# State-space scan in groups of 16 features by 8 states, two groups to each copy of the time step

## The chip, the core and the metric

One core of a Trainium2 chip runs the whole program in one launch. The metric is the device time in microseconds. The core has five engines that work side by side and meet only at semaphores: TensorE (PE; its weight loads are listed as PEld), VectorE (DVE), ScalarE (ACT), GpSimd (POOL) and SyncE (SP), which here issues nearly all transfers. Sixteen transfer engines move the data.

## The reference, cut to what matters

Two layers. The first (attention over heads within each token, and a gated feed-forward block) is not touched apart from a change of places in memory. The second is a Mamba mixer, in parallel with a mixture of experts (MoE) of 8 routed experts, top 2, and one shared, whose result is added. With 8 batches, T = 512 time steps, DI = 256 features and N = 16 states:

```
dt = softplus(dt_r @ dt_proj_w + dt_proj_b)
A = -exp(A_log)
def step(hst, inp):
    dt_t, B_t, C_t, u_t = inp
    dA = exp(dt_t[..., None] * A)                        # batch, DI, N
    dBu = dt_t[..., None] * B_t[:, None, :] * u_t[..., None]
    hst = dA * hst + dBu
    y = einsum('bdn,bn->bd', hst, C_t)
    return hst, y
_, ys = lax.scan(step, h0, xs)                           # over time
y = (ys + u * D) * silu(z)
return y @ out_proj_w
```

## The kernel before

**Groups.** A batch has 256 x 16 = 4096 rows (feature, state) of 512 time steps. They are worked in 32 groups of 128 partitions, 8 features by 16 states each. `order` lists them: s is the half of the features, i the place within a block of 32 features, j one of four blocks. The 32 steps of the loop (k) of a batch each carry one group and, at fixed steps, the other work, on every engine in the order in which the code lists it; no engine reorders.

**One group.** TensorE multiplies dt times u (split in three bf16 parts, `block_in`) with the constant `spread`, so that each feature's row stands in all its partitions (`spread_du`, L2044, into one of two buffers `p_du`). VectorE multiplies by B (`inject`, L1928) and scans along time (`scan`, L1937): h = decay * h + input, into one of NA = 12 buffers `hs`. ScalarE has made the decay before, exp(dt * A), three groups ahead (`decay`, L1832). GpSimd multiplies two groups at a time by C (`times_c`, L1694), and TensorE sums over the states with the constant `gather` (`gather_y`, L2058) into `p_y`.

**The copies of the time step.** The exponential needs dt of each feature in all its partitions. dt is stored to DRAM (`dt_rows`) and read back by SP with a broadcast, 1 MB at a time, for four groups (i fixed, j = 0 to 3); the exponential then works in place. Copy n goes to one of four homes (`home`, `quad`): `decays0`, `decays1`, a part of `slots`, and a part of `y_xr`, later another part of `slots`:

```
rows = dt_d[b % 2, s, 8 * i:8 * i + 8].unsqueeze(1).to_broadcast([8, N, 4 * T])
sp.dma_start(home(n), rows).then_inc(decays_in[quad(n)].sem, 16)
```

`load_decays` first waits until the scans of the copy that had that home are done, and until dt is stored. SP issues copies at steps 2, 6, 10, 14, 18 (the last five of the batch) and 22, 26, 30 (the first three of the next). `decay` of every fourth group waits for its copy.

In the first layer, `qb` is loaded in a like manner, four copies of 1 MB together (L421), each from 8 rows to 16 heads with the heads outermost: `to_broadcast([H, DH, 4 * T])`, H = 16.

**The MoE.** Its work is planned in units: one of the shared expert at step 4 of a batch and four pairs of token tiles at 12, 18, 24, 30, in batches 1 to 6 (24 pairs in all). For a unit at step g: TensorE's `gate` (tile t at step g + t; L2079 shared, L2086 routed), ScalarE's Silu (`gate`, L1846, at g + 1 into `sg`; for g = 12 at 14), TensorE's `up` (g + 3, g + 4; L2094, L2097), VectorE's `half` (g + 4, L1957: `hid` = up * `sg`), TensorE's `down` (g + 6, g + 7; L2109, L2117), ScalarE's `weigh`. ScalarE's Silu waits for `half` of the unit before, and `half` waits for `down` of the unit before. SP loads the rows of the tokens of a pair (`load_rows`), and at steps 4, 10, 16, 22 its weights, both experts at once, into one of three places for a pair (`load_weights`).

**The preparation of the next batch** is spread over the same steps: Silus at 5, x_proj (TensorE) at 8, dt_proj at 10 and 12, softplus on ScalarE and VectorE from 11 to 16 (`dt_in`, `exp_z`, `one_more`, `log_in`, `softplus_cut`, `softplus_end`), dt and dt times u on GpSimd at 17 and 19 (`steps`), their parts on ScalarE and VectorE at 19 to 26, the store of dt at 18 and 20, the stacking of the parts by SP at 21 to 27. B and C of the next batch are read back to all partitions at 16 (`repeat_bc`).

## Time and profile before

| | us |
|---|---|
| three runs: median, lowest, highest | 1220.29, 1201.12, 1225.29 |
| the profiled execution: time | 1207.66 |
| its span, first to last instruction | 1205.9 |
| the first scan of the second layer starts | 482.59 |

A time of a view is in us from the start of the span. "Busy" is the time in which an engine works; "idle before" is the time in which it stood ahead of these instructions, and the releaser is the instruction or transfer whose end let it go. A share of the transfer engines is the mean of the sixteen, and the clock is the share of TensorE's full 2.4 GHz that was granted.

### The profile page before, as it was taken

What the parts mean: (1) busy time and instruction counts of PE and PEld (TensorE: products, weight loads), DVE (VectorE), ACT (ScalarE), POOL (GpSimd) and SP (SyncE); (2) the same over time, 40 slices, a digit from 0 to 9 for tenths busy, and PEclk for the clock granted to TensorE, in tenths of its full rate; (3) what the DMA queues carried; (4) which work ended last, traced back from release to release, by engine and by line L of the source; (5) the groups of instructions that cost most, each with busy time, mean ns of one, the idle gap of its engine ahead of it and who ended that gap; (6) DMA issues with size and microseconds to landing.
All of it is one profiled execution on the core that took longest, in us unless ns stands there. A gap on an engine that the chain in (4) does not pass through costs nothing. (4 is left out here: it accounts for less than half of the span.)

```text
span 1205.9 us, 12240 instructions
## 1 busy us (share of the span) xinstructions
PE 858.3 (71%) x3584; PEld 411.2 (34%) x3584; DVE 930.2 (77%) x1253; ACT 524.0 (43%) x760; POOL 607.0 (50%) x358
## 2 busy tenths in 40 slices
PE   3667878878787856577568777787677777764554
PEld 0123333333343323244335434345434434421111
DVE  3467887878977453899757968969968969989896
ACT  0012223123122512465467567675576666762330
POOL 1021031122112470458647746548857857769986
PEclk9569788799896877689789979888979979875765
DMA  4886746667370252766775766776876776656661
GB/s 129 209 178 153 186 138 158 175 149 192 100 171 12 59 162 68 159 160 180 194 196 173 201 176 190 189 186 185 192 202 179 182 207 188 208 127 131 152 131 32
DMA packets 101055, 191.75 MB, mean 159 GB/s; under 512 B 12379, under 2 KB 66332, under 8 KB 88572
## 3 DMA queue, kind: packets, MB, share of 16 engines
q1 hardware_dynamic: 89724, 182.54, 57.4%
q0 software_dynamic: 11264, 8.43, 4.1%
q8 instruction: 29, 0.48, 0.2%
q14 instruction: 38, 0.31, 0.1%
HBM read 146.54 MB, written 31.80 MB: 148 GB/s over the span
## 5 line engine op out<-in xcount | busy, mean ns | idle before, releaser
L1694 POOL TENSOR_TENSOR hs<-hs,c_rep 128x1024 f32<-128x1024 f32 x123 | 310.6, 2525 | 160.4 <-DVE hs L1937 159.0
L2044 PE MATMUL p_s_du<-block_in,spread 96*128 96x512 bf16 x256 | 112.7, 444 | 163.1 <-DVE hs L1937 159.9
L1928 DVE TENSOR_TENSOR p_s_du<-p_s_du,b_rep 128x512 f32<-128x512 f32 x256 | 174.3, 681 | 19.3 <-PE p_s_du L2044 19.3
L1937 DVE TENSOR_TENSOR_SCAN hs<-decays,p_s_du 128x512 f32<-128x512 f32 x132 | 161.1, 1221 | 13.9 <-DVE p_s_du L1928 0.5
L1937 DVE TENSOR_TENSOR_SCAN hs<-slots,p_s_du 128x512 f32<-128x512 f32 x100 | 122.1, 1221 | 11.1 <-ACT slots L1832 0.8
L804 DVE TENSOR_TENSOR value_prod<-p_eb_y_acc,v 128x512 f32<-128x512 f32 x128 | 84.0, 684 | 55.9 <-PE p_eb_y_acc L1111 45.2
L1832 ACT ACTIVATE decays<-decays,a_neg 128x512 f32<-128x512 f32 x132 | 91.6, 717 | 71.8 <-DMA decays<-dt_rows 64.1
L2044 PEld LDWEIGHTS p_s_du<-block_in,spread 96*128 96x128 bf16 x256 | 25.7, 101 | 283.5 <-DVE hs L1937 238.5
L1728 POOL DMA_INDIRECT y_xr<-moe_sums,position x64 | 106.2, 1659 | 13.9 <-issue 8.3
L515 POOL TENSOR_TENSOR sc<-ex,ex_part 128x1024 f32<-128x1024 f32 x8 | 17.0, 2130 | 172.9 <-ACT ex_part L621 172.9
L2058 PE MATMUL p_eb_y_acc<-hs,gather 128*32 128x512 f32 x512 | 87.6, 764 | 6.9 <-POOL hs L1694 4.3
L1832 ACT ACTIVATE slots<-slots,a_neg 128x512 f32<-128x512 f32 x100 | 67.3, 716 | 55.7 <-DMA slots<-dt_rows 55.5
L1957 DVE SCALAR_TENSOR_TENSOR y_hid<-p_a_gu,sg 128x1024 f32<-128x1024 f32 (+1 forms) x32 | 37.7, 1178 | 58.3 <-PE p_a_gu L2094 42.1
L780 DVE TENSOR_TENSOR score_prod<-qb,p_k_misc 128x2048 f32<-128x2048 f32 x32 | 72.4, 2282 | 12.3 <-issue 6.9
L532 POOL TENSOR_TENSOR root<-var,half 128x8 f32<-128x8 f32 x8 | 13.2, 1648 | 96.4 <-DVE var L853 96.4
L2016 PE MATMUL p_k_misc<-y_ht,wtap 128*128 128x512 f32 x112 | 56.9, 613 | 4.6 <-ACT conv L1797 4.6
L2097 PE MATMUL p_a_gu<-xgt,wm 128*128 128x256 f32 x184 | 49.0, 389 | 13.8 <-ACT sg L1846 13.8
L1846 ACT ACTIVATE sg<-p_a_gu 128x1024 f32<-128x1024 f32 (+1 forms) x32 | 31.9, 998 | 58.9 <-PE p_a_gu L2086 50.9
L2117 PEld LDWEIGHTS p_acc_o<-wm,y_hid 128*128 128x128 f32 x368 | 54.2, 211 | 8.9 <-issue 6.2
L2086 PE MATMUL p_a_gu<-xgt,wm 128*128 128x256 f32 x184 | 53.0, 414 | 4.9 <-issue 4.9
L1075 PE MATMUL p_s_du<-score_prod,sum_d 128*32 128x512 f32 x256 | 48.0, 832 | 11.9 <-DVE score_prod L780 11.9
L1111 PE MATMUL p_eb_y_acc<-stack,over_d 96*128 96x512 bf16 x128 | 46.3, 422 | 11.4 <-DVE value_prod L804 7.8
(191 smaller groups left out, 1713.6 us busy)
## 6 DMA issues: line engine op xcount, KB each, us to landing
decays<-dt_rows SPq DMA_DIRECT2D x33, 1024.0 KB
qb<-rq_rows SPq DMA_DIRECT2D x32, 1024.0 KB, 13.5
slots<-dt_rows SPq DMA_DIRECT2D x25, 1024.0 KB
wm<-in_wmoe SPq DMA_DIRECT2D x48, 384.0 KB
moe_rows<-zeros SPq DMA_DIRECT2D x8, 774.0 KB, 6.1
stack<-ex_part SPq DMA_DIRECT2D x96, 64.0 KB
block_in<-y_part SPq DMA_DIRECT2D x192, 32.0 KB
y_xr<-dt_rows SPq DMA_DIRECT2D x6, 1024.0 KB
```

Source lines behind the costliest of these rows:

```text
L780: nc.vector.tensor_tensor(score_prod[:, i % 2], qb[:, i], p_k[:].unsqueeze(1).to_broadcast([128, 4, T]), ALU.mult)\
L804: nc.vector.tensor_tensor(value_prod[:, n % NP], p_eb[:, n % 2], v[:, b % NV], ALU.mult).then_inc(weighed.sem, 1)
L1694: nc.gpsimd.tensor_tensor(hs[:, n:n + 2], hs[:, n:n + 2], c_rep[p][:].unsqueeze(1).to_broadcast([128, 2, T]), ALU.mult)\
L1728: nc.gpsimd.indirect_dma_start(xr[:, b - 1, t], None, moe["sums"][grp], bass.IndirectOffsetOnAxis(ap=position[:, grp, kk, TT * i + t:TT * ...
L1832: nc.scalar.activation(decay_of, decay_of, ACT.Exp, scale=a_neg[:, g:g + 1]).then_inc(da_done.sem, 1)
L1928: nc.vector.tensor_tensor(p_du[:, k % 2], p_du[:, k % 2], b_rep[p][:], ALU.mult).then_inc(dbu_done.sem, 1)
L1937: nc.vector.tensor_tensor_scan(hs[:, n % NA], home(8 * (b - 1) + k // 4)[:, bass.ts(j, T)], p_du[:, k % 2], 0.0, ALU.mult, ALU.add).then_i ...
L2016: ins = nc.tensor.matmul(bank(b, U0 + n)[:, :], wtap[:, k, bass.ts(n, 128)], ht[:, b % 2, k:k + T], start=(k == 0), stop=(k == CONV - 1))
L2044: nc.tensor.matmul(p_du[:, k % 2], spread[:, i], block_in[:, (2 * b + s) % NB, j], start=True, stop=True).then_inc(du_full.sem, 1)
L2058: ins = nc.tensor.matmul(p_y[32 * j:32 * j + 32], w["gather"][:, i], hs[:, (GROUPS * (b - 1) + k) % NA], start=(i == 0), stop=(i == 3))
L2086: ins = nc.tensor.matmul(p_gu[:, t, bass.ts(f, 256)], wm[:, j % NR, t, bass.ts(f, 128)], xgt[:, j % 2, t], start=True, stop=True)
L2117: ins = nc.tensor.matmul(p_o[:, bass.ts(2 * t + i, 128)], hid[:, t, 256 * f + 128 * i:256 * f + 128 * i + 128], wm[:, j % NR, t, 2 * FF1 + ...
```

## The change

A group now has 16 features (DH2) by 8 states (NH). Two groups, of the lower and the upper half of the states (h = 0, 1), need the same copy of the time step, so a copy of 16 rows serves eight groups and a batch needs four. The exponential of h = 0 writes elsewhere (`first_half`, in batch 1 the scan's own buffer `hs`), that of h = 1 in place. There are three homes for copies (`steps_of`), and copies are issued at steps 1 and 9 (the last two of the batch) and 22 and 26 (the first two of the next). `b_rep` and `c_rep` hold both halves of the states, 512 KB each instead of 256. ScalarE has a wait at every eighth group for scans that free `first_half`. The first three exponentials of batch 1 move from the end of the first layer's ScalarE program to behind the wait for its last x1.

Places in memory are shuffled to make room: `hid` goes, and `half` writes into `sg`, so that the Silu of a unit waits for `down` of the unit before; weights have five places for one expert instead of three for two, and the second expert's weights are loaded three or four steps after the first's. Rows of tokens and results of the MoE are moved two to a run. `x` of the first layer is numbered backwards.

```
-    spread = np.zeros((3, 32, 4, 128), np.float32)
-    for i in range(4):
+    spread = np.zeros((3, 32, 2, 128), np.float32)
+    for i in range(2):
         for p in range(128):
-            spread[:, i * 8 + p // N, i, p] = 1
+            spread[:, i * DH2 + p // NH, i, p] = 1
...
-            for k in range(layer1["ahead"]):
-                layer1["decay"](1, k)
...
-    order = [(s, j, i) for s in range(ST) for i in range(4) for j in range(4)]
+    order = [(s, j, i, h) for s in range(ST) for i in range(2) for h in range(2) for j in range(4)]
+
+    def decay_of(b, k):
+
+        j, h, n = order[k][1], order[k][3], 4 * (b - 1) + k // 8
+        if h:
+            return steps_of[n % 3][:, bass.ts(j, T)]
+        if b == 1:
+            return hs[:, k % NA]
+        return first_half[n >= QS][:, bass.ts(j, T)]
...
-    ROWS, WEIGHTS = (1, 6, 13, 21), (4, 10, 16, 22)
+    ROWS, WEIGHTS = (1, 6, 13, 21), ((4, 10, 16, 22), (7, 13, 20, 26))
...
-            sp.dma_start(xg[:, j % NX, 0:2 * n], moe["rows"][grp][512 * i:512 * i + 256 * n].rearrange("(s p) c -> p s c", p=128))\
+            sp.dma_start(xg[:, j % NX, 0:2 * n].rearrange("p (t s) c -> p t (s c)", s=2),
+                         moe["rows"][grp][512 * i:512 * i + 256 * n].rearrange("(t p s) c -> p t (s c)", p=128, s=2))\
                 .then_inc(xg_in[j % NX].sem, 16)
...
+            r = (2 * j + t) % NR
+            before_it = j - 2 if t else j - 3
+            if before_it >= 0:
+                sp.wait_ge(down_done.sem, down_done.at(pair_unit[before_it]))
                 hold(sp)
+            expert = sp.value_load(tile_expert[0:1, grp, 2 * i + t:2 * i + t + 1], min_val=0, max_val=E)
+            sp.dma_start(wm[:, r], io["wmoe"][bass.ds(expert, 1)].rearrange("o p c -> p (o c)")).then_inc(wm_in[r].sem, 16)
...
-            rows = dt_d[b % 2, s, 8 * i:8 * i + 8].unsqueeze(1).to_broadcast([8, N, 4 * T])
-            sp.dma_start(home(n), rows).then_inc(decays_in[quad(n)].sem, 16)
+            rows = dt_d[b % 2, s, DH2 * i:DH2 * i + DH2].unsqueeze(1).to_broadcast([DH2, NH, 4 * T])
+            sp.dma_start(steps_of[n % 3], rows).then_inc(steps_in[n % 3].sem, 16)
...
-                rows = bc_d[N * i:N * i + N].unsqueeze(0).to_broadcast([128 // N, N, T])
-                sp.dma_start(tile[p][:], rows).then_inc(bc_in.sem, 16)
+                rows = bc_d[N * i:N * i + N].rearrange("(n h) t -> n (h t)", h=2).unsqueeze(0).to_broadcast([DH2, NH, 2 * T])
+                sp.dma_start(tile[p][:].rearrange("p h t -> p (h t)"), rows).then_inc(bc_in.sem, 16)
...
-                if b == 1 and k in (4, 8, 12, 15, 18):
-                    load_decays(1, {4: 3, 8: 4, 12: 5, 15: 6, 18: 7}[k])
-                if 1 < b <= B and k % 4 == 2 and k < 20:
-                    load_decays(b, (k + 10) // 4)
+                if 1 < b <= B and k == 1:
+                    load_steps(b, 2)
+                if b <= B and k == 9:
+                    load_steps(b, 3)
...
-                if nxt and k % 4 == 2 and k > 20:
-                    load_decays(b + 1, (k - 22) // 4)
+                if nxt and k in (22, 26):
+                    load_steps(b + 1, (k - 22) // 4)
...
         def decay(b, k):
...
+            if k % 8 == 0:
+                act.wait_ge(steps_in[n % 3].sem, steps_in[n % 3].at(n // 3 + 1))
...
+                if b > 1:
+                    act.wait_ge(scanned.sem, scanned.at(b, k - 4) if k else scanned.at(b - 1, GROUPS - 4))
+            nc.scalar.activation(decay_of(b, k), steps_of[n % 3][:, bass.ts(j, T)], ACT.Exp, scale=a_neg[:, g:g + 1]).then_inc(da_done.sem, 1)
...
             act.wait_ge(g_full.sem, g_full.at(v))
-            act.wait_ge(half_done.sem, half_done.at(v - 1))
+            act.wait_ge(down_done.sem, down_done.at(v - 1))
...
-            dve.wait_ge(down_done.sem, down_done.at(v - 1))
             n = size(j)
-            nc.vector.scalar_tensor_tensor(hid[:, 0:n], p_gu[:, 0:n], 1.0 / 3.0 if j is None else 1.0, sg[:, 0:n], ALU.mult, ALU.mult)\
+            nc.vector.scalar_tensor_tensor(sg[:, 0:n], p_gu[:, 0:n], 1.0 / 3.0 if j is None else 1.0, sg[:, 0:n], ALU.mult, ALU.mult)\
                 .then_inc(half_done.sem, 1)
```

## Rows read from the trace of the kernel before

**Rows 1.** Page, busy time and share of the span by engine.

```profile
PE 858.3 (71%) x3584; PEld 411.2 (34%) x3584; DVE 930.2 (77%) x1253; ACT 524.0 (43%) x760; POOL 607.0 (50%) x358
```

**Rows 2.** Groups of VectorE, 480 to 1206 us: busy, mean ns | idle before, releasers.

```profile
L1928 DVE TENSOR_TENSOR p_s_du<-p_s_du,b_rep 128x512 f32<-128x512 f32 x256 | 174.3, 681 | 19.3 <-PE p_s_du L2044 19.3
...
L1937 DVE TENSOR_TENSOR_SCAN hs<-slots,p_s_du 128x512 f32<-128x512 f32 x100 | 122.1, 1221 | 11.1 <-ACT slots L1832 0.8 <-DVE p_s_du L1928 0.5
L1957 DVE SCALAR_TENSOR_TENSOR y_hid<-p_a_gu,sg 128x1024 f32<-128x1024 f32 x30 | 36.4, 1213 | 58.3 <-PE p_a_gu L2094 42.1 <-PE p_a_gu L2097 16.0
```

**Rows 3.** Waits of ScalarE and TensorE, 470 to 1206 us: total, times, longest.

```profile
ACT decays L1832 <- DMA decays<-dt_rows: 64.1, 18, 10.7
ACT slots L1832 <- DMA slots<-dt_rows: 55.5, 11, 10.3
...
PE p_a_gu L2094 <- ACT sg L1846: 17.3, 7, 5.2
```

**Rows 4.** In order of time, batch 5: start, duration, [idle before <- releaser].

```profile
873.05 0.72 ACT L1832 ACTIVATE slots<-slots,a_neg 128x512 f32<-128x512 f32 x1 [10.32 <-DMA slots<-dt_rows]
...
876.16 2.08 PE L2094 MATMUL p_a_gu<-y_xt,shared_w 128*128 128x512 f32 x2 [5.25 <-ACT sg L1846]
...
883.88 1.22 DVE L1957 SCALAR_TENSOR_TENSOR y_hid<-p_a_gu,sg 128x1024 f32<-128x1024 f32 x1 [8.85 <-PE p_a_gu L2094]
```

**Rows 5.** In order of time, the same place in batches 4 and 7.

```profile
783.10 1.22 PE L2094 MATMUL p_a_gu<-y_xt,shared_w 128*128 128x512 f32 x2 [0.33 <-ACT sg L1846]
...
790.77 1.23 DVE L1957 SCALAR_TENSOR_TENSOR y_hid<-p_a_gu,sg 128x1024 f32<-128x1024 f32 x1 [4.64 <-PE p_a_gu L2094]
...
1059.45 1.23 DVE L1957 SCALAR_TENSOR_TENSOR y_hid<-p_a_gu,sg 128x1024 f32<-128x1024 f32 x1 [2.47 <-PE p_a_gu L2094]
```

**Rows 6.** In order of time, the end of batch 1.

```profile
561.32 0.72 SPq L1575 DMA_DIRECT2D decays<-dt_rows  x1
...
576.77 0.72 ACT L1832 ACTIVATE decays<-decays,a_neg 128x512 f32<-128x512 f32 x1 [10.67 <-DMA decays<-dt_rows]
...
582.90 0.70 DVE L1928 TENSOR_TENSOR p_s_du<-p_s_du,b_rep 128x512 f32<-128x512 f32 x1 [6.59 <-PE p_s_du L2044]
```

**Rows 7.** Two stretches (last columns: clock, transfer share, GB/s); landing of `qb`, 150 to 230.

```profile
1120.00:1124.00 4.00, 1.16 (x2) 0.21 (x2) 3.78 (x5) 1.55 (x3) 3.84 (x3) 0.50 0.63 133
192.00:196.00 4.00, 3.73 (x21) 1.35 (x19) 3.84 (x7) 0.00 (x0) 0.00 (x0) 0.81 1.03 225
...
DMA to landing us min/median/max: 7.2/12.9/18.7
```

**Rows 8.** In order of time, VectorE at steps 15 and 16 of batch 2, then step 16 of batch 4.

```profile
629.61 1.23 DVE L1907 SCALAR_TENSOR_TENSOR dtu<-conv,dtu 128x1024 f32<-128x1024 f32 x1 [3.38 <-ACT conv L1808]
...
638.65 1.23 DVE L1957 SCALAR_TENSOR_TENSOR y_hid<-p_a_gu,sg 128x1024 f32<-128x1024 f32 x1 [5.89 <-PE p_a_gu L2097]
...
813.49 1.22 DVE L1957 SCALAR_TENSOR_TENSOR y_hid<-p_a_gu,sg 128x1024 f32<-128x1024 f32 x1 [2.04 <-PE p_a_gu L2097]
```

**Rows 9.** In order of time, the start of the second layer.

```profile
471.22 1.28 ACT L1832 ACT_TABLE_LOAD   x1
...
481.19 0.69 DVE L830 TENSOR_TENSOR x<-p_acc_o,x 128x512 f32<-128x512 f32 x1 [6.54 <-PE p_acc_o L1150]
...
482.59 1.22 DVE L1937 TENSOR_TENSOR_SCAN hs<-decays,p_s_du 128x512 f32<-128x512 f32 x1
```

**Rows 10.** In order of time, batch 4: `down` and the waits near it, steps 25 to 31.

```profile
841.85 1.14 PE L2117 MATMUL p_acc_o<-wm,y_hid 128*128 128x128 f32 x8
...
843.67 0.69 DVE L1922 TENSOR_TENSOR y_part<-conv,y_part 128x512 bf16<-128x512 f32 x1 [0.99 <-ACT y_part L1821]
...
854.82 1.03 ACT L1846 ACTIVATE sg<-p_a_gu 128x1024 f32<-128x1024 f32 x1 [2.31 <-PE p_a_gu L2086]
```

**Rows 11.** One stretch of batch 5 (columns as in rows 7).

```profile
872.00:876.00 4.00, 0.00 (x0) 0.00 (x0) 2.19 (x3) 2.92 (x3) 3.84 (x3) 0.59 1.02 172
```

**Rows 12.** Transfers of token rows (`xg`, L1511), whole span: issue to landing.

```profile
DMA to landing us min/median/max: 10.0/15.7/19.5
```

More of the change, by code:

```diff
@@ L73, in constants @@
     ident = np.eye(128, dtype=np.float32)
-    spread = np.zeros((3, 32, 4, 128), np.float32)
-    for i in range(4):
+    spread = np.zeros((3, 32, 2, 128), np.float32)
+    for i in range(2):
         for p in range(128):
-            spread[:, i * 8 + p // N, i, p] = 1
-    gather = np.zeros((128, 4, 32), np.float32)
-    for i in range(4):
+            spread[:, i * DH2 + p // NH, i, p] = 1
+    gather = np.zeros((128, 2, 32), np.float32)
+    for i in range(2):
         for p in range(128):
-            gather[p, i, i * 8 + p // N] = 1
+            gather[p, i, i * DH2 + p // NH] = 1
     part = np.arange(128)
@@ L104, in constants @@
         "c_ident": ident,
-        "c_spread": spread.reshape(96, 4, 128),
+        "c_spread": spread.reshape(96, 2, 128),
         "c_gather": gather,
@@ L1340, in layer1 @@
     by_row = slots[:].rearrange("p r c -> p (r c)")
[L1341 to L1353 removed]
+    steps_of = [early("steps0", [128, 4 * T])[:], early("steps1", [128, 4 * T])[:], by_row[:, 0:4 * T]]
     spread, a_neg, ht, wtap, ur = (first[n] for n in ("spread", "a_neg", "ht", "wtap", "ur"))
[L1356 removed]
+    sz, b_rep, c_rep = ([early(f"{n}0", [128, *shape]), None] for n, shape in (("sz", [ST, T]), ("b_rep", [2, T]), ("c_rep", [2, T])))
     xr = sb("y_xr", [128, B, TT, D])
[L1358 removed]
+    first_half = [xr[:, B // 2:].rearrange("p b t d -> p (b t d)"), by_row[:, 4 * T:8 * T]]
     yt = sb("yt", [128, ST, T])
[L1360 removed]
+    wm = sb("wm", [128, NR, 3 * FF1])
     xg = sb("xg", [128, NX, 4, D + 1])
@@ L1396, in layer1 @@
     dt_out = [count(f"dt_out{i}", 1, 16) for i in range(ST)]
-    decays_in = [count(f"decays_in{i}", 1, 16) for i in range(4)]
+    steps_in = [count(f"steps_in{i}", 1, 16) for i in range(3)]
     du_full = count("du_full", GROUPS)
@@ L1413, in layer1 @@
     down_done = count("down_done", 1)
-    wm_in = [count(f"wm_in{i}", 2, 16) for i in range(NR)]
+    wm_in = [count(f"wm_in{i}", 1, 16) for i in range(NR)]
     xg_in = [count(f"xg_in{i}", 1, 16) for i in range(NX)]
@@ L1455, in pair_at, with use @@
         return [pair] if pair < 2 * NPAIR else []
+    def use(pair, t):
+        return sum((2 * q + r) % NR == (2 * pair + t) % NR for q in range(pair + 1) for r in range(size(q)) if 2 * q + r <= 2 * pair + t)
     def turned(pair):
@@ L1549, in store_dt, with wait_steps, load_steps @@
             if b > 2:
-                for q in range(4 * s, 4 * s + 4):
-                    wait_decays(b - 2, q)
+                for m in (2 * s, 2 * s + 1):
+                    wait_steps(b - 2, m)
             sp.dma_start(dt_d[b % 2, s].rearrange("r (j t) -> j r t", j=4), dtu[:, 0, s]).then_inc(dt_out[s].sem, 16)
-        def wait_decays(b, q):
-            n = 8 * (b - 1) + q
-            sp.wait_ge(decays_in[quad(n)].sem, decays_in[quad(n)].at(use(n)))
+        def wait_steps(b, m):
+            n = 4 * (b - 1) + m
+            sp.wait_ge(steps_in[n % 3].sem, steps_in[n % 3].at(n // 3 + 1))
             hold(sp)
-        def load_decays(b, q):
-            n = 8 * (b - 1) + q
-            s, i = divmod(q, 4)
-            if n >= 3 and n != Q4:
-                c, last = divmod(n - 3 if n < Q4 else n - 4, 8)
-                sp.wait_ge(scanned.sem, scanned.at(c + 1, 4 * last + 4))
+        def load_steps(b, m):
+            n = 4 * (b - 1) + m
+            s, i = divmod(m, 2)
+            if n >= 3:
+                c, last = divmod(n - 3, 4)
+                sp.wait_ge(scanned.sem, scanned.at(c + 1, 8 * last + 8))
                 hold(sp)
-            if n == Q4:
-                wait_tail()
-            if n in (2, QS):
+            if n == 2:
                 for kk in range(2):
-                    sp.wait_ge((before["sent"] if n == 2 else sent)[kk], 16 * GT)
+                    sp.wait_ge(before["sent"][kk], 16 * GT)
                     hold(sp)
@@ L1897, in main @@
             act.wait_ge(before["x1"].sem, before["x1"].at(B))
+            for k in range(AHEAD):
+                decay(1, k)
             schedule(batch, tail)
-        return dict(ahead=AHEAD, convolved=convolved, gated=gated, silu_u=silu_u, silu_z=silu_z, copy_xd=copy_xd, dt_in=dt_in, exp_z=exp_z,
-                    one_more=one_more, log_in=log_in, first_part=first_part, second_part=second_part, decay=decay), main
+        return dict(convolved=convolved, gated=gated, silu_u=silu_u, silu_z=silu_z, copy_xd=copy_xd, dt_in=dt_in, exp_z=exp_z,
+                    one_more=one_more, log_in=log_in, first_part=first_part, second_part=second_part), main
     def vector(dve):
@@ L2039, in spread_du @@
         def spread_du(b, k):
-            s, j, i = order[k]
+            s, j, i, h = order[k]
             if k % SEG == 0:
@@ L2056, in gather_y @@
             for k in range(4 * q, 4 * q + 4):
-                s, j, i = order[k]
-                ins = nc.tensor.matmul(p_y[32 * j:32 * j + 32], w["gather"][:, i], hs[:, (GROUPS * (b - 1) + k) % NA], start=(i == 0), stop=(i == 3))
+                s, j, i, h = order[k]
+                ins = nc.tensor.matmul(p_y[32 * j:32 * j + 32], w["gather"][:, i], hs[:, (GROUPS * (b - 1) + k) % NA], start=(i == 0 and h == 0), stop=(i == 1 and h == 1))
             ins.then_inc(gathered.sem, 1)
@@ L2108, in down @@
                 for i in range(TT):
[L2109 removed]
+                    ins = nc.tensor.matmul(p_acc[:, bass.ts(i, D)], sg[:, t, bass.ts(i, 128)],
                                            shared[:, 2 * FF1 + 128 * t:2 * FF1 + 128 * t + 128], start=(t == 0 and i == 0), stop=False)
```

123 lines of the change are left out of this document (58 added, 65 removed).

## The prediction, made before the change was run

> **What bounds the kernel now.** I read four views in this order. First the busy shares [rows 1]: VectorE is the fullest engine, 77% of the span; nothing else comes near it in the second layer. Then VectorE's groups of instructions there [rows 2]: each of the 256 groups costs 0.681 us (times B, L1928) and 1.221 us (scan, L1937), 487 us of the 723 us from the first scan at 482.59 us to the end of the span. The change touches none of these durations. So time can only come out of VectorE's idle time, which the same rows give: 58.3 us before the MoE's product `half` (L1957), nearly all of it waiting for TensorE's `up`, 19.3 us before the multiplication by B, waiting for the matmul that spreads dt times u, and 0.8 us for a decay. Read alone, that says that the copies of the time step (64 of 1 MB) don't matter. The next view says otherwise [rows 3]: ScalarE waits 64.1 and 55.5 us for those copies in two of their three homes, and at step 8 of the batches TensorE in turn waits 17.3 us for ScalarE's Silu (L1846). ScalarE works in order, so a Silu stands behind the exponential (L1832) that waits for a copy; TensorE's `up` stands behind the Silu, `half` behind `up`, and the next scan behind `half`.
>
> The last view, the engines in order of time, shows one such chain in batch 5 [rows 4]: ScalarE waits 10.32 us for a copy, TensorE 5.25 us for the Silu behind it, VectorE 8.85 us for `up`. In batch 4 the same place has TensorE waiting only 0.33 us for the Silu, and `half` still waits 4.64 us [rows 5]: between `up`'s two halves TensorE has the gather, the output projection and x_proj. That is a floor which this change leaves alone.
>
> **What the change does to the copies.** Today a batch takes eight copies, each broadcast from 8 rows to 128 partitions, one for 4 groups. After it takes four, each from 16 rows, one for 8 groups: 32 MB less in all. B and C double, 8 batches x 2 x 256 KB = 4 MB more. SP issues a copy today 7 steps of k before ScalarE wants it (step 22 for 29, step 26 for 33, and so on); after, three of the four have 11 or 12 steps (26 for 37, 1 for 13, 9 for 21), and only the first of a batch keeps 7 (22 for 29).
>
> A copy issued at 561.32 ends ScalarE's wait at 576.77 [rows 6]: 15.5 us to land. A step of k takes 2.8 us (a batch of some 89 us by 32), so 7 steps are 19.5 us, of which SP's own lateness leaves less than 15. With 11 steps, 31 us, the wait is gone even at today's landing time. For the first copy of a batch the landing time decides, and the nearest rows are two stretches of the transfer engines [rows 7]. From 1120 to 1124, with little but these copies and the small indirect fetches in flight, the 16 engines were busy 0.63 and moved 133 GB/s. From 192 to 196, in the first layer, where `qb` is loaded in copies of 1 MB, 16 outermost, they were busy 1.03 and moved 225 GB/s; of the four issued together the first landed after 7.2 us and the last after 18.7, so some 4 us for each. The new copy has 16 rows outermost like `qb`, and I take 7 us for one with no other in front of it, with 4 and 15.5 as ends.
>
> The share of 0.63 against 1.03 [rows 7] is what a rule of the Trainium skill bears on ("DMA: Bandwidth & Descriptors", section "Why a DMA increments its semaphore by 16 and not by 1"): a transfer that SP issues runs on the largest number of engines up to 16 that divides the outermost size of both sides, so an outermost 8 means 8 engines. By that rule, the trace agrees. By bytes alone, without the rule, each copy would land as late as now and the sum below would be 6.6 us smaller.
>
> **The sum, against the profiled execution (span 1205.9 us, time 1207.66).** Gains are those of VectorE's waits that rest on a late copy:
> - Step 8 of each batch: TensorE's waits for the Silu, 17.3 us in seven of them [rows 3], each passed on to `half`. With no late copy the Silu starts when its gate matmuls end; what stays is small, 0.33 us in batch 4 [rows 5]; I keep 0.6 of the 17.3. Gain 16.7, with half of it as the lower end.
> - End of batch 1: ScalarE waits 10.67 us for batch 2's first copy; behind it stands the copy of the transposed tokens (L1839), behind that TensorE's gate, and behind that the spread matmul for which VectorE waits 6.59 us [rows 6]. This is a first copy, so it needs the shorter landing: issued no later than now, it lands some 8 us earlier, of 10.67, and VectorE hardly waits. Gain 6.6; ends 0 and 6.6.
> - Batch 2, steps 15 and 16, behind another late copy: VectorE waits 3.38 and 5.89 us where batch 4 has none and 2.04 [rows 8]. Gain 3.38 + 3.85 = 7.2.
> - VectorE's own wait for a decay [rows 2]: 0.8.
>
> Together 31.3 us.
>
> Costs. (1) The first three exponentials of batch 1 write `hs`, which lies where the first layer still works, so they move from behind their table load at 471.22 to behind x1 (L830, ended 481.88); scan 0 started at 482.59 [rows 9]. One exponential lies beside the multiplication by B, which is as long: nothing, or the table load of 1.28 us too if that isn't done before the wait. I take 1.4; the other end is 0. (2) `hid` is gone and `half` writes into `sg`, so a Silu now waits for the previous unit's `down` instead of its `half`. For four of five units `down`'s second part stands on TensorE right behind the gate that the Silu waits for anyway, 1.14 us in batch 4 [rows 10]. Queued behind the Silu on ScalarE are the decays (three groups ahead of VectorE, so covered) and, at step 25, the second part of dt times u, for which VectorE already waits 0.99 us there [rows 10]. Exposed between once and in five batches: 1.1 to 5.7; I take 3. At the other units `up` comes two steps later, and two groups of VectorE's work, 3.8 us, cover it. (3) At every eighth group ScalarE waits for VectorE's scan five groups back. As it does that exponential three groups ahead, VectorE must be within a step of it; the Silus of those steps need TensorE's work of the same step anyway, so nobody waits for the lead that is lost: 0. (4) The second expert's weights move from steps 4, 10, 16, 22 to 7, 13, 20, 26, wanted at 13, 19, 25, 31; at 20 and 26 SP stands until `down` of two pairs before has ended. Behind it on SP are the store of the second half of dt, a copy with 11 steps of room, and the stacking. Covered by a shorter queue; the price without that cover is a rival. (5) B and C: issued at 16, wanted at 32: 0. (6) Token rows and results move in runs of two rows, half as many packets; the order of `x` and the smaller constants cost nothing on any path: 0.
>
> Net 31.3 - 1.4 - 3 = 26.9, so 1207.7 - 26.9 = 1180.8. The median of the runs shown, 1220.29, lies 12.6 above the profiled execution, and their ends are 1201 and 1225. Either the excess is more of the same waiting, which goes, or something else, which stays; no row tells, so I add half of it: **1187 us**.
>
> **Rivals.**
> - *More comes back.* After TensorE's wait its granted clock was down, 0.59 around 874 us [rows 11], and `up`'s first half took 2.08 us against 1.22 in batch 4. In batch 7 `half` waited just 2.47 [rows 5]. If the clock stays up at step 8, the floor falls from 4.64 towards 2.47 in six batches, 13 us more: 1168 from the profiled time, 1174 with half the excess. Against it: in batch 4 TensorE barely waited for the Silu and `half` still waited 4.64. The Trainium skill ("TensorE: Matmul & The Clock Gate", Part 1) has the lower clock as the default and activity as what releases it, which is this rival's case.
> - *The waits only change their name.* TensorE's own order, and dt_proj behind x_proj, are late next; half of the 16.7 and half of the 7.2 come back, and the 6.6: 18.6 - 4.4 = 14 us. 1194, or 1206 with the runs' whole excess. For it: the 2.04 us at step 16 with no copy in the way [rows 8].
> - *Weights late: slower than before.* In batch 4 `down` of step 25 ended at 842.99; step 31's gate ended as the Silu started, at 854.82 [rows 10]: 12 us for the second expert's weights, some 11 without the gate itself, as SP can't issue them before. Token rows today take a median of 15.7 us to land and at most 19.5 [rows 12]. If the queue stays as long, TensorE stands 4.8 us (at most 8.6) at step 31, ahead of the next spread matmul, so VectorE does too: six batches, 29 (52) us. With the first copies as late as now, -24.7 + 4.4 + 29 = 9 us slower: 1216, or 1229 on the runs' median, and 1251 at the upper end. It decides from a landing time of 11 us on. Against it: 28 MB less, in copies shaped like `qb`'s.
> - *The change doesn't speed up a copy.* Then the end of batch 1 is lost: 1187 + 6.6 = 1194.
>
> **Chances.** Forecast 0.5, more 0.15, changed names or copies no faster 0.24, late weights 0.11. A measurement of this kernel can tell about 2%, 24 us, from no change; faster by that is under 1196. The forecast lies there with four fifths, the first rival wholly, the middle ones in small part: 0.6 faster, 0.32 within 2%, 0.08 slower. The range takes in the first rival, the second with the runs' excess, and the first reach of the third: 1165 to 1214.
>
> **What the next profile would show.** 32 copies; the transfer engines' share near 1 while one is in flight; ScalarE's waits for them near zero apart from step 29; TensorE's waits for the Silu at step 8 gone and `half` there waiting 2.5 to 4.7 us in every batch; scans at 1.221 us as before. I am wrong if TensorE's gate (L2086 now) waits for weights, if a Silu waits for `down` and VectorE behind it by more than a microsecond a batch, or if VectorE starts to wait for decays.

## The result, and the profile after

The change made the kernel faster: 1177.97 us, the median of 10 runs (1172.93 to 1179.64), against 1219.26 us for the kernel before on the same chip (10 runs, 1201.12 to 1231.05). The ratio is 0.9737, with a 95% interval of 0.9696 to 0.9778. Ratios in this document compare only the runs within 1.5% of the fastest of their kernel and set, so they differ from the quotients of the medians (0.966 here), while medians and ranges are of all runs. The profiled execution took 1176.27 us, its span is 1174.5.

The page's first lines, busy time and share of the span by engine, and VectorE's three groups in the second layer:

```profile
PE 845.2 (72%) x3584; PEld 404.0 (34%) x3584; DVE 919.4 (78%) x1253; ACT 520.9 (44%) x760; POOL 606.2 (52%) x358
...
L1941 DVE TENSOR_TENSOR p_s_du<-p_s_du,b_rep 128x512 f32<-128x512 f32 x256 | 174.2, 680 | 10.2 <-PE p_s_du L2056 10.2
L1949 DVE TENSOR_TENSOR_SCAN hs<-slots,p_s_du 128x512 f32<-128x512 f32 x108 | 131.8, 1221 | 11.1 <-DVE p_s_du L1941 0.5
...
L1969 DVE SCALAR_TENSOR_TENSOR sg<-p_a_gu,sg 128x1024 f32<-128x1024 f32 (+1 forms) x32 | 37.8, 1182 | 44.0 <-PE p_a_gu L2106 24.4 <-PE p_a_gu L2109 18.5 <-issue 1.2
```

The durations of these three are those of [rows 2], to the nanosecond or nearly; the idle times are not: 44.0 us before `half` where there were 58.3, 10.2 us before the multiplication by B where there were 19.3. From the first scan to the end of the span the second layer takes 691.8 us instead of 723.3. These 31.5 us are all of it; the first scan starts where it did (482.67, 482.59 before). By the starts of the scans, 17.7 of them lie at step 8 of the batches, 6.7 at the end of batch 1, 5.8 at steps 15 and 16 of batch 2, and 1.3, gains less losses, elsewhere.

VectorE's busy time fell too, by 10.8 us of the page (930.2 before). It lies in the two products that make the parts of dt times u (L1917 and L1922 before, L1930 and L1935 after): 45.8 us before, 34.6 after. Such a product takes 0.68 or 0.69 us when none of GpSimd's products is running as it starts. Otherwise, in all 48 cases of the two traces, it ends 0.54 to 0.77 us after that one, however early it starts. Step 22 of batch 5 shows it, before and then after:

```profile
924.78 2.96 POOL L1694 TENSOR_TENSOR hs<-hs,c_rep 128x1024 f32<-128x1024 f32 x1
925.04 3.26 DVE L1922 TENSOR_TENSOR y_part<-conv,y_part 128x512 bf16<-128x512 f32 x1
...
896.25 2.95 POOL L1695 TENSOR_TENSOR hs<-hs,c_rep 128x1024 f32<-128x1024 f32 x1
897.99 1.77 DVE L1935 TENSOR_TENSOR y_part<-conv,y_part 128x512 bf16<-128x512 f32 x1
```

VectorE comes later to the second one, as `half` ahead of it waits, and both end 0.56 us behind GpSimd's. From one scan to the next is 6.2 us in both kernels: there the shorter product gains nothing, and the wait costs nothing.

The waits after (total, times, longest), ScalarE's, VectorE's and TensorE's, to be laid beside [rows 3]:

```profile
ACT L1857 <- PE p_acc_o L2129: 106.6, 24, 8.3
ACT slots L1843 <- DVE hs L1949: 48.9, 11, 13.7
...
DVE sg L1969 <- PE p_a_gu L2106: 24.4, 7, 4.9
DVE sg L1969 <- PE p_a_gu L2109: 18.5, 10, 3.2
DVE p_s_du L1941 <- PE p_s_du L2056: 10.2, 15, 1.5
...
PE p_a_gu L2109 <- ACT sg L1857: 14.9, 10, 2.6
PE p_acc_o L2083 <- ACT os L1863: 12.0, 6, 2.0
```

No line of ScalarE's waits for a copy of the time step is left; TensorE's 17.3 us for the Silu at step 8 have become 2.4 (two times, not shown). The largest new wait, 106.6 us for `down`, is of ScalarE, which is busy 44% of the span.

The trace in order of time: the first scan; the issue of batch 2's first copy and the exponential that reads it; then the gather (L2070), the output projection (L2138) and `half` (L1969) at step 8 of batches 4 and 5; then GpSimd's product, the projection and `half` at step 8 of batch 8.

```profile
482.67 1.22 DVE L1949 TENSOR_TENSOR_SCAN hs<-hs,p_s_du 128x512 f32<-128x512 f32 x1 [0.18 <-ACT hs L1843]
...
554.18 0.58 SPq L1574 DMA_DIRECT2D steps<-dt_rows  x1
...
568.49 0.74 ACT L1843 ACTIVATE y_xr<-steps,a_neg 128x512 f32<-128x512 f32 x1
...
764.68 1.94 PE L2070 MATMUL p_eb_y_acc<-hs,gather 128*32 128x512 f32 x8
766.54 1.88 PE L2138 MATMUL p_eb_y_acc<-wo,yt 128*128 128x128 f32 x8
...
771.33 1.23 DVE L1969 SCALAR_TENSOR_TENSOR sg<-p_a_gu,sg 128x1024 f32<-128x1024 f32 x1 [4.07 <-PE p_a_gu L2106]
...
851.51 1.07 PE L2070 MATMUL p_eb_y_acc<-hs,gather 128*32 128x512 f32 x8
852.50 1.16 PE L2138 MATMUL p_eb_y_acc<-wo,yt 128*128 128x128 f32 x8
...
856.56 1.23 DVE L1969 SCALAR_TENSOR_TENSOR sg<-p_a_gu,sg 128x1024 f32<-128x1024 f32 x1 [2.53 <-PE p_a_gu L2106]
...
1104.07 1.86 POOL L1702 TENSOR_TENSOR yt<-yt,sz 128x512 f32<-128x512 f32 x1
...
1105.98 2.08 PE L2138 MATMUL p_eb_y_acc<-wo,yt 128*128 128x128 f32 x8 [2.19 <-POOL yt L1702]
...
1109.99 1.23 DVE L1969 SCALAR_TENSOR_TENSOR sg<-p_a_gu,sg 128x1024 f32<-128x1024 f32 x1 [4.88 <-PE p_a_gu L2106]
```

The chain of [rows 4] is gone: at step 8 of batch 5 `half` waits 2.53 us instead of 8.85. Batch 4 waits 4.07 where it waited 4.64 [rows 5]. What makes 1.54 us between batches 4 and 5 is the two groups of matmuls between `up`'s halves, 3.82 us in one and 2.23 in the other, and the clock granted in these stretches (length; busy us and number of instructions of PE, PEld, DVE, ACT, POOL; clock, transfer share, GB/s):

```profile
762.00:764.00 2.00, 0.50 (x2) 0.40 (x3) 1.90 (x3) 1.98 (x4) 1.97 (x1) 1.00 0.00 0
764.00:766.00 2.00, 2.00 (x10) 0.20 (x8) 1.84 (x3) 1.99 (x3) 0.56 (x1) 0.67 0.00 0
766.00:768.00 2.00, 2.00 (x11) 1.46 (x8) 1.22 (x1) 2.00 (x6) 1.80 (x1) 0.50 0.64 193
...
848.00:850.00 2.00, 0.39 (x1) 0.10 (x1) 1.90 (x3) 1.91 (x2) 1.61 (x1) 1.00 0.49 138
850.00:852.00 2.00, 1.72 (x11) 0.55 (x11) 1.90 (x3) 2.00 (x4) 1.85 (x2) 1.00 0.15 47
852.00:854.00 2.00, 2.00 (x18) 1.31 (x11) 1.91 (x3) 1.97 (x3) 2.00 (x2) 1.00 0.61 103
```

The clock is 0.50 from 766 in batch 4, the level of 1.2 GHz, and 1.00 in batch 5, 2.4 GHz. In batch 8 something else was late next. TensorE's wait for the Silu, 3.75 us there before, is gone, but the projection waits 2.19 us for GpSimd's product, which stands behind the fetches of the MoE's results, and `half` waits 4.88 where it waited 3.61.

By batches, in us from the first scan of one to the first of the next (the last to the end of the span), for the kernels of which the text below speaks (e1, e9 and e8 are experiments):

| batch | before | after | e1 | e9 | e8 |
|---|---|---|---|---|---|
| 1 | 101.1 | 93.4 | 94.3 | 104.5 | 96.4 |
| 2 | 95.7 | 89.2 | 85.3 | 88.8 | 83.4 |
| 3 | 88.7 | 84.3 | 85.1 | 86.7 | 78.4 |
| 4 | 87.9 | 86.2 | 83.5 | 84.8 | 78.1 |
| 5 | 93.5 | 85.2 | 85.2 | 86.3 | 78.9 |
| 6 | 89.7 | 85.2 | 85.2 | 86.0 | 79.6 |
| 7 | 78.2 | 78.2 | 78.2 | 76.4 | 75.8 |
| 8 | 88.5 | 90.2 | 90.3 | 88.9 | 87.9 |

### The profile page after: what moved, and what is told of

Read it like the earlier page. It is cut to its first block and busy times, and to the rows that moved or that the text cites. A ratio compares the mean times of both kernels' runs of the same rounds, so it can differ in the third digit from the quotient of the medians.

```text
span 1174.5 us, 12173 instructions
## 1 busy us (share of the span) xinstructions
PE 845.2 (72%) x3584; PEld 404.0 (34%) x3584; DVE 919.4 (78%) x1253; ACT 520.9 (44%) x760; POOL 606.2 (52%) x358
## 2 busy tenths in 40 slices
DMA packets 85022, 161.47 MB, mean 137 GB/s; under 512 B 12603, under 2 KB 54748, under 8 KB 76636
## 5 line engine op out<-in xcount | busy, mean ns | idle before, releaser
L1941 DVE TENSOR_TENSOR p_s_du<-p_s_du,b_rep 128x512 f32<-128x512 f32 x256 | 174.2, 680 | 10.2 <-PE p_s_du L2056 10.2
L1949 DVE TENSOR_TENSOR_SCAN hs<-slots,p_s_du 128x512 f32<-128x512 f32 x108 | 131.8, 1221 | 11.1 <-DVE p_s_du L1941 0.5
L1949 DVE TENSOR_TENSOR_SCAN hs<-steps,p_s_du 128x512 f32<-128x512 f32 x88 | 107.4, 1221 | 9.1 <-issue 0.4
L2070 PE MATMUL p_eb_y_acc<-hs,gather 128*32 128x512 f32 x512 | 84.8, 740 | 9.1 <-POOL hs L1695 4.3
L1857 ACT ACT_TABLE_LOAD x32 | 41.1, 1283 | 106.7 <-PE p_acc_o L2129 106.6
L1969 DVE SCALAR_TENSOR_TENSOR sg<-p_a_gu,sg 128x1024 f32<-128x1024 f32 (+1 forms) x32 | 37.8, 1182 | 44.0 <-PE p_a_gu L2106 24.4
L2109 PE MATMUL p_a_gu<-xgt,wm 128*128 128x256 f32 x184 | 53.7, 418 | 15.1 <-ACT sg L1857 14.9
L1843 ACT ACTIVATE steps<-steps,a_neg 128x512 f32<-128x512 f32 x88 | 60.0, 718 | 0.1
L1074 PE MATMUL p_s_du<-score_prod,sum_d 128*32 128x512 f32 x256 | 48.0, 833 | 13.3 <-DVE score_prod L779 13.3
L1949 DVE TENSOR_TENSOR_SCAN hs<-y_xr,p_s_du 128x512 f32<-128x512 f32 x44 | 53.7, 1221 | 4.7 <-DVE p_s_du L1941 0.5
L1110 PE MATMUL p_eb_y_acc<-stack,over_d 96*128 96x512 bf16 x128 | 45.8, 417 | 11.5 <-DVE value_prod L803 10.3
L2129 PEld LDWEIGHTS p_acc_o<-wm,sg 128*128 128x128 f32 x368 | 51.0, 201 | 8.5 <-issue 6.5
L2129 PE MATMUL p_acc_o<-wm,sg 128*128 128x128 f32 x368 | 50.8, 283 | 0.0
```

The lines of the kernel that those rows point to most:

```text
L1843: nc.scalar.activation(decay_of(b, k), steps_of[n % 3][:, bass.ts(j, T)], ACT.Exp, scale=a_neg[:, g:g + 1]).then_inc(da_done.sem, 1)
L1941: nc.vector.tensor_tensor(p_du[:, k % 2], p_du[:, k % 2], b_rep[p][:, order[k][3]], ALU.mult).then_inc(dbu_done.sem, 1)
L1949: nc.vector.tensor_tensor_scan(hs[:, n % NA], decay_of(b, k), p_du[:, k % 2], 0.0, ALU.mult, ALU.add).then_inc(scanned.sem, 1)
L2070: ins = nc.tensor.matmul(p_y[32 * j:32 * j + 32], w["gather"][:, i], hs[:, (GROUPS * (b - 1) + k) % NA], start=(i == 0 and h == 0), stop=( ...
L2109: ins = nc.tensor.matmul(p_gu[:, t, bass.ts(f, 256)], wm[:, (2 * j + t) % NR, FF1 + 128 * f:FF1 + 128 * f + 128], xgt[:, j % 2, t], start= ...
L2129: ins = nc.tensor.matmul(p_o[:, bass.ts(2 * t + i, 128)], sg[:, t, 256 * f + 128 * i:256 * f + 128 * i + 128], wm[:, (2 * j + t) % NR, 2 * ...
```

## Experiments

The theory: all of the gain is VectorE's waits behind late copies of the time step, by the way ScalarE's exponential, Silu, `up`, `half`. The change makes the copies early in three ways at once: half as many, 16 rows outermost instead of 8, and 11 or 12 steps of lead for three of four. Rivals: the gain lies elsewhere (fewer packets, the moved loads), or each of the three ways is needed.

**e1: the kernel before, only the shape of the copies changed.** The 128 partitions are numbered states by features, so that a copy, with the same 1 MB, has 16 outermost. Still 64 copies, at their old places.

```diff
-rows = dt_d[b % 2, s, 8 * i:8 * i + 8].unsqueeze(1).to_broadcast([8, N, 4 * T])
+rows = dt_d[b % 2, s, 8 * i:8 * i + 8].unsqueeze(0).to_broadcast([N, 8, 4 * T])
```
(and `spread`, `gather`, `a_log`, B and C numbered alike; the copies of B and C, 256 KB each, get 16 outermost with them, which no run sets apart)

> The kernel before, with one thing altered: partitions of a group are states by features instead of features by states, so that a copy of the time step (and of B and C) is broadcast with 16 outermost instead of 8. Still 64 copies, still 7 steps ahead, the same bytes. If the landing time of a copy is what matters, nearly all of ScalarE's waits for copies go (143 us to under 30) and the time falls to 1176 to 1192, ratio 0.965 to 0.977. If it is the bytes and the number of copies, the time stays at 1205 to 1222. If it is the longer lead, the time stays as well.

1173.05 us (1161.36 to 1176.73), ratio 0.9744 [0.9634, 0.9855]: the whole gain of the change, from one of its three ways, and 3 us under the expected range. Its second layer takes 687.1 us in the trace. ScalarE's waits for the copies in e1's trace (143.3 us in three homes before, 31.6 here, all in batches 7 and 8), and two stretches with a copy in flight:

```profile
ACT slots L1832 <- DMA slots<-dt_rows: 24.4, 4, 14.7
ACT decays L1832 <- DMA decays<-dt_rows: 7.2, 1, 7.2
```
```profile
1128.00:1132.00 4.00, 1.39 (x4) 0.21 (x3) 3.79 (x5) 0.00 (x0) 3.55 (x4) 0.50 0.98 232
1132.00:1136.00 4.00, 2.48 (x10) 0.30 (x9) 3.78 (x4) 2.56 (x4) 3.84 (x2) 0.50 0.72 158
```

In these five waits the exponential started 7.0 to 7.5 us after SP issued the copy. In the thirty such waits of over 0.3 us before, it was 12.4 to 28.0 us.

**e2: the changed kernel, its copies with 8 outermost again.** The reverse: half the copies and the long lead stay, the shape goes.

```diff
-rows = dt_d[b % 2, s, DH2 * i:DH2 * i + DH2].unsqueeze(1).to_broadcast([DH2, NH, 4 * T])
+rows = dt_d[b % 2, s, DH2 * i:DH2 * i + DH2].unsqueeze(0).to_broadcast([NH, DH2, 4 * T])
```

> The changed kernel with the opposite alteration: states by features, so that a copy and B and C are broadcast with 8 outermost. Still 32 copies, still 11 to 12 steps ahead but for the first of a batch. If landing time and lead together matter, ScalarE waits again at step 29 and the second expert's weights queue longer: 5 to 30 us over the changed kernel, 1183 to 1208. If half the bytes are enough by themselves: 1175 to 1181.

1175.97 us (1170.94 to 1181.83), 0.9811 [0.9725, 0.9898]: no loss against the change that these runs can tell, so the theory's case of the expectation missed and the other held. The second layer takes 694.4 us in the trace, 691.8 in the change's. The transfers are as slow as they were, 0.63 of the engines as in [rows 7], and still ScalarE waits for only one of them, 0.4 us (that one took 14.0 us). A stretch of e2 with a copy in flight; then batch 2's first copy and the exponential that reads it:

```profile
1076.00:1080.00 4.00, 2.03 (x9) 0.30 (x9) 3.81 (x5) 0.00 (x0) 3.84 (x4) 0.50 0.63 129
```
```profile
548.52 0.72 SPq L1574 DMA_DIRECT2D steps<-dt_rows  x1
...
562.81 0.73 ACT L1843 ACTIVATE y_xr<-steps,a_neg 128x512 f32<-128x512 f32 x1
```

It is issued 14.3 us before it is wanted. In [rows 6] that was 4.8 us: issued at 561.32, wanted from 576.77 - 10.67 = 566.10 on, though both stand at the same steps of the program. So the copy of [rows 6], which took 15.5 us, was late because SP came late to it, more than because it took long.

**e3: e1, and `half` writes into `sg`.** This adds to e1 the change's wait of a Silu for `down`.

```diff
-act.wait_ge(half_done.sem, half_done.at(v - 1))
+act.wait_ge(down_done.sem, down_done.at(v - 1))
```
(`hid` replaced by `sg` in `half` and `down`)

> The first run's kernel with the other half of the change that can cost: half writes into sg, so a Silu waits for the previous unit's down. If that wait costs what was reckoned, 1 to 6 us over the first run's kernel; if it is hidden, no difference beyond 0.3%; if the wait on ScalarE that the changed kernel shows for down (106.6 us) is passed on, 10 us and more.

1172.77 us (1166.38 to 1187.02), 0.9744 [0.9662, 0.9827], against 1173.05 for e1 on the same chip: no cost that these runs can tell. As both scatter by 15 us and more, the 1 to 6 us that were reckoned aren't excluded. The profiled execution was the longest of the five, 1187.02 us, so only the times are used.

**e4: the changed kernel, token rows and results moved row by row as before.**

```diff
-sp.dma_start(xg[:, j % NX, 0:2 * n].rearrange("p (t s) c -> p t (s c)", s=2),
-             moe["rows"][grp][512 * i:512 * i + 256 * n].rearrange("(t p s) c -> p t (s c)", p=128, s=2))
+sp.dma_start(xg[:, j % NX, 0:2 * n], moe["rows"][grp][512 * i:512 * i + 256 * n].rearrange("(s p) c -> p s c", p=128))
```
(and the store of `os` likewise)

> The changed kernel with token rows and results of the MoE moved one row to a run again, twice the packets for these. Reckoned at 0: within 0.3% of the changed kernel, 1174 to 1182. If the smaller number of packets was a part of the gain: 1185 and more.

1175.99 us (1172.42 to 1182.15), 0.9812 [0.9723, 0.9901]. 96798 packets instead of 85022, a second layer of 689.5 us in the trace, and no difference that the runs can tell: the gain doesn't lie there.

**e5 and e6: e2 with shorter leads.** Both keep the 32 copies with 8 outermost. e5 issues all of them 7 steps ahead, as the kernel before does; e6 4 steps ahead. The edit of e5:

```diff
-if 1 < b <= B and k == 1:
+if 1 < b <= B and k == 6:
...
-if b <= B and k == 9:
+if b <= B and k == 14:
...
-if nxt and k in (22, 26):
-    load_steps(b + 1, (k - 22) // 4)
+if nxt and k in (22, 30):
+    load_steps(b + 1, (k - 22) // 8)
```

> The second run's kernel (changed kernel, copies broadcast with 8 outermost) with its lead taken away: copies are issued 7 steps before ScalarE wants them, as in the kernel before, at steps 22, 30, 6 and 14. Still 32 copies. If lead is what let the slow copies arrive in time, ScalarE waits for copies again and the time goes up by 8 to 30 us over the second run (1184 to 1206). If half as many copies is what did it (a shorter queue), it stays within 0.5%: 1170 to 1182.

1177.65 us (1170.89 to 1178.9), 0.9635 [0.9566, 0.9703]; before took 1219.88 in this set. The theory's case missed again: with neither shape nor lead, half as many copies give the whole gain. The rest of the change is still in e5 (weights one expert at a time, rows two to a run), so half as many copies alone, in the kernel before, are not shown; nor is a longer lead alone.

The edit of e6, against e5:

```diff
-if 1 < b <= B and k == 6:
+if 1 < b <= B and k == 1:
+    load_steps(b, 1)
+if 1 < b <= B and k == 9:
...
-if b <= B and k == 14:
+if b <= B and k == 17:
...
-if nxt and k in (22, 30):
-    load_steps(b + 1, (k - 22) // 8)
+if nxt and k == 25:
+    load_steps(b + 1, 0)
```

> As the run before it, with copies issued only 4 steps ahead (25, 33, 9, 17). A step is 2.7 us and a copy took 15.5 us to land in the kernel before, so each of the 31 copies is late by 4 us or more; ScalarE waits over 120 us in all and the Silus at steps 5, 14 and 31 stand behind that. If lateness of copies is what VectorE pays for, 20 to 60 us over the second run; if not, within 1%.

1205.17 us (1202.57 to 1211.65), 0.9865 [0.9805, 0.9924]: 28 us slower than e5, as expected in size, with fewer waits of ScalarE for copies than I thought: 38.3 us in all, not over 120. Its largest waits for copies, VectorE's for the spread matmul, and one copy, from issue to the exponential that waits for it:

```profile
ACT slots L1845 <- DMA steps<-dt_rows: 17.2, 3, 8.8
ACT y_xr L1845 <- DMA steps<-dt_rows: 13.0, 2, 6.5
...
DVE p_s_du L1943 <- PE p_s_du L2058: 34.5, 27, 5.3
```
```profile
835.31 0.70 SPq L1574 DMA_DIRECT2D steps<-dt_rows  x1
...
849.25 0.72 ACT L1845 ACTIVATE slots<-steps,a_neg 128x512 f32<-128x512 f32 x1 [6.14 <-DMA steps<-dt_rows]
```

So lateness does cost, by the in-order way that the theory names, and 13.9 us is what this copy with 8 outermost takes to land. In ten of the twelve such waits of e2, e5 and e6 it was 13.1 to 14.7 us, in the others 16.7 and 18.8. For the first copy of a batch, e6's 4 steps left 4.6 to 10.8 us between issue and need, e5's 7 steps 13.8 to 16.0 in batches 2 to 7: just enough, as long as SP issues when the program says.

**Why either way is enough: the queue.** This part is argued from the traces of these runs; none sets the queue's length alone. GB/s in 40 equal slices from 600 to 1000 us, the kernel before, e1 and e2:

```profile
GB/s 184 193 196 189 168 163 195 204 211 192 174 173 176 176 210 176 187 212 181 195 188 177 185 204 148 185 213 193 210 216 184 171 169 180 177 190 200 217 217 186
```
```profile
GB/s 263 242 120 56 238 209 260 279 178 223 234 53 97 207 208 233 231 233 219 149 94 225 212 277 279 225 231 241 55 190 214 231 297 110 221 227 172 77 236 172
```
```profile
GB/s 171 105 81 145 175 176 178 177 224 185 4 105 135 158 166 172 178 184 84 42 137 158 196 238 183 226 173 95 95 166 162 152 196 177 217 146 45 120 160 160
```

The kernel before never falls under 148: no slice of 10 us in 400 shows a gap in its transfers. e1 moves as many bytes and has holes down to 53, e2 down to 4. An estimate from rows: a copy of 1.05 MB at the 133 GB/s of [rows 7] is 7.9 us, eight of a batch 63. A batch of 89 us moves 16.8 MB at the mean of 189 GB/s; the half that isn't copies, 8.4 MB, is 36 us at 232. That is up to 99 us of transfers for a batch of 89, less what overlaps. With e1's 232 GB/s the copies take 36 us, with half as many 32: 72 or 68 us, and the queue drains. Other transfers show it as well: the 256 KB loads of `y_xt` in the second layer take a median of 16.3 us to land before, 3.2 after, and 11.1 in e2. The trace of the kernel before shows the jam on SP too, ahead of the late copy of [rows 6]:

```profile
549.68 6.82 SPq L1544 DMA_DIRECT2D block_in<-y_part  x1
```

One issue of SP took 6.82 us; the median of the 144 at this line is 0.59. The longest at that line is 8.78 in e9, which keeps the copies as they were, and 1.5 to 1.9 us in the change and the other nine experiments.

**e7 and e8: `half` one step later.** In the changed kernel (e7) and in e1 (e8) `half` is put behind the next step's scan. No byte moves otherwise; this asks what the 44.0 us left before `half` are.

```diff
-for _, j, v in due(b, k, 4):
+for _, j, v in due(b, k, 5):
```

> The changed kernel with one number altered: VectorE does half one step later (5 steps behind the gate instead of 4), so that it stands behind another group's work instead of in front of it. VectorE still waits 44 us before half, 24.4 us of it at step 8 in 7 waits and 18.5 us in 10 others. If these are TensorE's order and nothing else, a group of 1.9 us covers that much of each of the 17: 20 to 30 us less than the changed kernel, 1146 to 1158. If down, which then starts later, holds up the next spread matmul instead, no difference.

1145.13 us (1142.56 to 1150.95), 0.9385 [0.9318, 0.9452]: a microsecond under the expected range. `half` waits 3.6 us in all instead of 44.0.

> The first run's kernel (kernel before, copies with 16 outermost) with half one step later. It waits 35.9 us before half in 12 waits: 18 to 25 us less than the first run's kernel, 1148 to 1157, if TensorE's order is the reason.

1135.52 us (1134.4 to 1146.57), 0.9331 [0.9254, 0.9408], better than expected, and the fastest kernel here, 84 us faster than before by the medians. In the traces the second layer is 28.6 us shorter than e1's (658.5, 687.1), and e7's is 28.5 us shorter than the change's (663.3, 691.8). The rest of the distances lies ahead of the first scan, which none of these edits touches: it starts at 485.71 in e1's trace and 474.12 in e8's. VectorE's group for `half` in e8:

```profile
L1957 DVE SCALAR_TENSOR_TENSOR y_hid<-p_a_gu,sg 128x1024 f32<-128x1024 f32 (+1 forms) x32 | 37.4, 1170 | 3.4 <-PE p_a_gu L2094 3.4
```

The wait is 3.4 us. The "floor" was the place of `half` in VectorE's order, one step ahead of the end of `up`.

**e9: the same in the kernel before, with its copies as they were.**

```diff
-for _, j, v in due(b, k, 4):
+for _, j, v in due(b, k, 5):
```

> The kernel before with its 64 copies, 8 rows outermost, unchanged; only VectorE's half stands one step later, behind the next scan. Theory: late copies and the place of half are two causes that meet in the same wait of VectorE. The waits at step 8 (42 us in all before) and step 16 (16 us) lose about 2.8 us each, one step, where they are longer than that, so 15 to 35 us come back: 1180 to 1205, with ScalarE still waiting over 100 us for copies. Rival: the copies' queue sets the pace (8 copies of 1 MB in a batch at 133 GB/s are 63 us of it, beside all else), so that what half no longer waits for is waited for elsewhere: 1205 to 1220. Second rival: the place of half is the whole cause and the copies are only what shows: then 1135 to 1150, as without late copies.

1202.35 us (1184.91 to 1218.7), 0.9896 [0.9827, 0.9964]. The time lies in the theory's range, whose upper end meets the first rival's; the second rival is out. Waits of ScalarE for copies and of VectorE in e9:

```profile
ACT decays L1832 <- DMA decays<-dt_rows: 77.7, 17, 10.2
ACT slots L1832 <- DMA slots<-dt_rows: 55.6, 13, 9.2
...
DVE p_s_du L1928 <- PE p_s_du L2044: 47.7, 20, 8.0
...
DVE y_hid L1957 <- PE p_a_gu L2094: 3.7, 6, 0.7
```

`half` waits 3.7 us instead of 42.1, and the multiplication by B 47.7 instead of 19.3 [rows 2]. That speaks for the first rival, in good part: the late copies found the next instruction to hold up, and batches 2 to 6 take 85 to 89 us where e8 takes 78 to 83. Copies alone give 2.6% [1.5, 3.7], the place of `half` alone 1.0% [0.4, 1.7], both 6.7% [5.9, 7.5]: the two stood one behind the other. How much of that is scatter stays open: the profiled e9 is the fastest of its ten, and its second layer is 20.8 us shorter than before's, which with e1's 36.2 makes 57.0 of e8's 64.8.

**e10: e8 with `half` two steps later.**

```diff
-for _, j, v in due(b, k, 5):
+for _, j, v in due(b, k, 6):
```

> The kernel before with the copies 16 outermost and half two steps later instead of one. If TensorE's up still ends after the scan of the step that half now follows, another 5 to 15 us come back: 1120 to 1132. If up has ended by then, the later half only holds up TensorE's down, which stands in the same step, and the gate and the spread matmul behind it: 1136 to 1165. I expect the second, about 1145.

1186.49 us (1183.87 to 1189.99), 0.9813 [0.972, 0.9906]: the second case, as expected, but outside its range of 1136 to 1165: the price is 51 us over e8, not 10. VectorE's largest wait and ScalarE's (the table load of the Silu) in e10:

```profile
DVE p_s_du L1928 <- PE p_s_du L2044: 60.4, 44, 3.4
```
```profile
ACT L1846 <- DVE y_hid L1957: 65.2, 21, 5.5
```

Now the next Silu waits for `half`, TensorE's gate waits for it as well (39.6 us at L2086, 13.3 at L2079), and the spread matmul behind the gate is late.

## Why the prediction was right, and where not

The sum gave 26.9 us off the profiled execution; the traces show 31.4 (1207.66 to 1176.27). The medians add the runs' excess: 11.6 us before, 1.7 after. The way by which time comes back, late copy, Silu, `up`, `half`, is the one that the runs show (e1, e6), and 30.2 of the 31.5 us lie at the places that the sum names. "So time can only come out of VectorE's idle time" left out that two of its products are as long as GpSimd's lets them be (45.8 us before, 34.6 after). By its parts:

- *Step 8, 16.7 us.* `half`'s waits behind L2094 (42.1) fell by 17.7. The size is right for another mixture: 19.0 in batches 2 to 7, of which batches 3, 5 and 6 gave more than TensorE's wait for the Silu, and 1.3 lost in batch 8, where GpSimd was late next. That the two come so near is luck.
- *End of batch 1, 6.6 us.* The wait of 6.59 is gone, the greater part of the 9.1 us less before the multiplication by B. The reason was only half right. The 7 us for a copy of the new shape hold (7.0 to 7.5 in e1). But I set the landing time of 15.5 us against the room and concluded that the first copy needs the new shape. In e2 it lands in time with the old one, as SP issues it 14.3 us ahead of need instead of 4.8.
- *Batch 2, steps 15 and 16, 7.2 us.* 3.38 went, and 5.89 became 3.22: 6.1.
- *The decay, 0.8.* Gone.
- *The start, 1.4 us.* Over-sized: 0.08. The table load ended ahead of the wait (the scan waited 0.18 us for the exponential), so the lower end held.
- *A Silu behind `down`, 3 us at step 25.* It didn't show there. It shows at steps 20 and 22, behind the Silu of step 19. The sum left out that Silu's table load, which had started ahead of the gate's end (817.60 in batch 4, the Silu at 821.10) and now waits for `down` too (802.65, the Silu at 803.95). VectorE waits 0.41 to 0.76 us at step 20 of batches 1 to 6 for ScalarE's part behind it (L1930, 4.2 us in all), and `half` 0.46 to 1.73 us for `up` at step 22 of batches 1 to 5. So a sign of being wrong was there, more than a microsecond a batch. In batches 4 to 6 it cost nothing, as the product L1935 ends with GpSimd's in any case (6.2 us from scan to scan before and after). In batches 1 to 3 the interval at step 22 grew from 3.6 to 6.0, 6.1 and 4.7 us and that at step 20 of batches 1 and 2 by 0.4, while step 24 of these two fell from 4.7 to 3.0, where the product L1930 takes 1.17 us instead of 2.85, as GpSimd's runs beside it for less long: net 3.3 us. That is near the 3, by an exchange that the sum didn't have. e3's runs scatter too much to tell it.
- *Lead of 11 or 12 steps.* The step that failed, though it moved no number: "With 11 steps, 31 us, the wait is gone" credited the lead, and e5 shows that 7 steps do. With it failed "For the first copy of a batch the landing time decides": I took SP's lateness as given, and it is what half as many copies took away. The landing of a copy with 8 outermost hardly changed, 15.5 us in [rows 6] and 13.1 to 14.7 in ten of twelve waits with half as many. [rows 6] would have told it: the copy was issued 4.8 us before it was wanted.
- *Weights late (rival).* Not seen: TensorE's gate doesn't wait for weights in the profile after.
- *The waits only change their name, no faster copies (rivals).* The first showed in batch 8 alone. The second is out by e1's 7.0 to 7.5 us, but e2 shows that the faster copy wasn't needed.
- *More comes back (rival).* True for half of it: against the floor of 4.64 in batches 2 to 6, 6.2 of its 13 us. In batches 3 and 5 the floor fell to 2.53 us, in batch 5 with the clock at 1.00. The Trainium skill ("TensorE: Matmul & The Clock Gate", Part 1) has activity as what releases the clock; the stretches above don't decide it. TensorE was busy 0.50 of 2 us ahead of the fall in batch 4, and 0.39 of 2 us at the same place in batch 5, where nothing fell; no run here set this alone.
- *Half of the excess, 6.3 us.* All but 1.7 went. That fits more of the same waiting: the two kernels whose queue has no gap spread by 30 us and more from run to run (before 1201 to 1231, e9 1185 to 1219), those with 32 copies by 7 to 11, and with 64 faster copies e1 by 15, e8 by 12 and e10 by 6. No trace shows what the longer runs waited for, so it isn't shown.

So the forecast of 1187 was 9 us too high, half from the sum (4.5), half from the excess (4.6).

On the shape, the Trainium skill ("DMA: Bandwidth & Descriptors", section "Why a DMA increments its semaphore by 16 and not by 1") has an outermost 8 on 8 engines. By that rule, e1 and e2 agree: 0.98 against 0.63 of the engines. The shape decides in the kernel before (e1), and once there are half as many copies it is worth nothing that the runs can tell (e2).
